# Expert numbers of all tiles in TensorE registers, tiles without a loop

**Profiler page.** The page is one execution under the profiler, slowest core; times in us unless marked ns, Lnnn a source line. Parts: engine busy times, 40 slices in busy tenths (PEclk is TensorE's granted clock), DMA queues, the critical chain, the costliest instruction groups (busy, mean ns, idle before and its releaser), DMA issues.

```text
span 568.3 us, 14401 instructions
## 1 busy us (share of the span) xinstructions
PE 502.4 (88%) x4952; PEld 339.3 (60%) x4953; DVE 394.1 (69%) x1038; ACT 190.3 (33%) x589; POOL 198.2 (35%) x302
## 2 busy tenths in 40 slices
PE   7997999999999999999989999998962999999910
PEld 7664756566666666666545666665531667888700
DVE  3798898999999999996623788888520244555425
ACT  2244333233333333333112555544000034555400
POOL 4001214202222222222223767762677025555520
PEclk9999999999999999999985999999985899999975
DMA  7999578887888888851179566500222134444249
GB/s 273 360 322 334 175 205 272 280 301 239 291 276 266 280 283 269 279 187 36 37 210 257 172 201 189 172 0 2 72 105 102 57 85 128 131 138 129 86 154 289
DMA packets 67296, 108.65 MB, mean 191 GB/s; under 512 B 8195, under 2 KB 49077, under 8 KB 67256
## 3 DMA queue, kind: packets, MB, share of 16 engines
q1 hardware_dynamic: 60840, 97.70, 54.3%
q0 software_dynamic: 3792, 8.43, 4.2%
q10 hardware_dynamic: 2624, 1.97, 1.1%
HBM read 85.31 MB, written 24.72 MB: 194 GB/s over the span
## 4 chain that ended last, share of the span: by engine, by line
PE 75%; issue 7%; DMA 7%; DVE 6%; ACT 3%; POOL 1%; SPq 1%; ACTq 0%; POOLq 0%; DVEq 0%
PE banks L1065 15%; PE banks L1041 14%; PE banks L1424 7%; DMA ring<-in_ctx_dram 4%; PE banks L1322 4%; PE banks L1436 4%; PE banks L1053 3%; PE banks L1379 3%; PE banks L1078 3%; PE banks L1000 2%; DVE ctxT L1529 2%; PE banks L1418 2%; PE banks L1181 2%; PE banks L1174 2%; PE banks L1197 2%
## 5 line engine op out<-in xcount | busy, mean ns | idle before, releaser
L1529 DVE STREAM_TRANSPOSE ctxT<-ring 128x832 f32<-128x832 f32 x128 | 121.7, 1008 | 4.8 <-DMA ring<-in_ctx_dram 4.8
L1041 PE MATMUL banks<-ctxT,qT_all 32*64 32x416 f32 (+2 forms) x2048 | 93.9, 498 | 2.1 <-issue 1.3
L1065 PE MATMUL banks<-ring,prob 128*64 128x256 f32 (+1 forms) x832 | 93.6, 381 | 0.7 <-ACT prob L795 0.7
L1065 PEld LDWEIGHTS banks<-ring,prob 128*64 128x64 f32 (+1 forms) x832 | 58.6, 137 | 31.5 <-issue 4.2
L1041 PEld LDWEIGHTS banks<-ctxT,qT_all 32*64 32x64 f32 x2048 | 56.4, 131 | 31.2 <-issue 14.1
L717 POOL DMA_INDIRECT expert_out<-prob,dest x47 | 46.2, 984 | 57.2 <-DVE prob L1892 35.9
L611 POOL TENSOR_TENSOR var<-mv,eps 128x1 f32<-128x1 f32 x32 | 6.3, 195 | 166.5 <-DVE mv L1574 114.4
L808 ACT ACTIVATE prob<-banks,negmax 128x416 f32<-128x416 f32 (+2 forms) x80 | 41.0, 530 | 30.3 <-DVE negmax L1551 30.3
L1424 PE MATMUL banks<-ring,ctxT 128*128 x188 | 48.9, 382 | 0.4 <-ACT ctxT L919 0.3
L1885 DVE TENSOR_TENSOR ctxT<-banks,ctxT 128x128 f32<-128x128 f32 x47 | 13.7, 291 | 41.4 <-ACT ctxT L922 35.9
L647 POOL TENSOR_TENSOR ctxT<-ctxT,k_mask 128x1088 f32<-128x1088 f32 x16 | 33.1, 2066 | 21.6 <-ACT ctxT L873 21.6
(11 more groups left out here) (245 smaller groups left out, 903.5 us busy)
## 6 DMA issues: line engine op xcount, KB each, us to landing
ring<-in_ctx_dram SPq DMA_DIRECT2D x48, 1024.0 KB
qT_all<-q_by_pair SPq DMA_DIRECT2D x56, 128.0 KB, 8.9
ctxT<-rows_by_expert SPq DMA_DIRECT2D x47, 129.0 KB
rows_by_expert<-blank SPq DMA_DIRECT2D x12, 387.0 KB, 3.8
mid<-stage SPq DMA_DIRECT2D x31, 128.0 KB, 2.3
ring<-in_ctx_dram SPq DMA_DIRECT2D x16, 130.0 KB
ctxT<-mid SPq DMA_DIRECT2D x16, 128.0 KB, 2.4
qT_all<-mid SPq DMA_DIRECT2D x16, 128.0 KB, 2.5
```

Of the source, the lines that this page charges most:

```text
L1041: last = pe.matmul(S[a][64 * b:64 * b + 64, 0:KW[a]], q_rep[mine, r, c, 64 * b:64 * b + 64], ctxT[mine, c, b, 0:KW[a]], start=c == 0, stop ...
L1065: last = pe.matmul(U[64 * b:64 * b + 64, 0:D], probT[0:rows, k, 64 * b:64 * b + 64], ring[0:rows, r, b, k, :], start=k == 0, stop=k == KT)
L1529: dve.transpose(ctxT[:, c].rearrange("p b (k j) -> p (b k) j", j=Q), ring[:, r].rearrange("p b k c -> p (b k) c")[:, :, columns(c):columns ...
```

**Old kernel.**

- time, median of 3 runs: 568.94 us (566.32 to 573.47)
- profiled execution: time, span: 569.99 us, 568.3 us
- mean granted TensorE clock: 0.945
- TensorE busy: 502.4 us (88%)
- VectorE busy: 394.1 us (69%)
- ScalarE busy: 190.3 us (33%)
- GpSimd busy: 198.2 us (35%)
- DMA: 108.65 MB, mean 191 GB/s

**Reference program.**

```python
logits = flat @ router_w.T                                  # flat: 2048 x 256
topk_scores, topk_idx = top_k(logits + router_bias, 2)
topk_scores = softmax(topk_scores, axis=-1)
combine = zeros((N, 16)).at[arange(N)[:, None], topk_idx].add(topk_scores)
hidden = silu(flat @ gate_proj[e]) * (flat @ up_proj[e])    # for each expert e, 128 wide
out = sum_e combine[:, e] * (hidden @ down_proj[e])
out = out + shared part
```

**Patch.** All 47 expert numbers are loaded into 47 registers by two instructions, behind the waits that stand ahead of tile 0. Every use takes its own register, and the loop over tiles is gone: TensorE's instructions for all tiles stand one behind the other. The programs of the other engines are as they were, loops included.

```diff
-            expert_now = [pe.alloc_register(f"expert_now{r}") for r in range(ROWS)]
-            expert_old = [pe.alloc_register(f"expert_old{r}") for r in range(2)]
-            def load_experts(round_):
-                pe.load(expert_now, experts_i[0:1, bass.ds(round_ * ROWS, ROWS)])
-            def next_experts(round_):
-                for old, now in zip(expert_old, expert_now[2:]):
-                    pe.reg_mov(old, now)
-                load_experts(round_)
-                up = [pe.snap(reg, min_val=0, max_val=NE - 1) for reg in expert_now]
-                return up, [pe.snap(reg, min_val=0, max_val=NE - 1) for reg in expert_old] + up[0:2]
+            expert_regs = [pe.alloc_register(f"expert{s}") for s in range(SLOTS)]
+            def load_experts():
+                for lo in range(0, SLOTS, 24):
+                    pe.load(expert_regs[lo:lo + 24], experts_i[0:1, 1 + lo:1 + min(lo + 24, SLOTS)])
             def expert_of(s):
-                return pe.value_load(experts_i[0:1, s + 1:s + 2], min_val=0, max_val=NE - 1)
+                return pe.snap(expert_regs[s], min_val=0, max_val=NE - 1)
...
-                    gate_up(s - 1, 1 - p, experts[0][r] if experts else expert_of(s - 1))
+                    gate_up(s - 1, 1 - p, expert_of(s - 1))
                 if back3:
-                    back(s - 3, 1 - p, experts[1][r] if experts else expert_of(s - 3), first=not back5)
+                    back(s - 3, 1 - p, expert_of(s - 3), first=not back5)
...
             pe.wait_ge(place_ready, 2)
+            load_experts()
             for s in range(ROWS):
                 turn(s, s, 0, True, s >= 1, s >= 2, s >= 3, False)
             turn(ROWS, 0, 1, back5=False)
-            for s in range(ROWS + 1, 2 * ROWS):
-                turn(s, s % ROWS, 1)
-            load_experts(1)
-            with pe.Fori(2, SLOTS // ROWS) as it:
-                experts = next_experts(it)
-                for r in range(ROWS):
-                    turn(it * ROWS + r, r, it, experts=experts)
-            for s in range(SLOTS // ROWS * ROWS, SLOTS + 3):
+            for s in range(ROWS + 1, SLOTS):
+                turn(s, s % ROWS, s // ROWS)
+            for s in range(SLOTS, SLOTS + 3):
                 turn(s, s % ROWS, s // ROWS, s < SLOTS, s < SLOTS + 1, s < SLOTS + 2)
```

More of the change, by code:

```diff
@@ L1437, in back, with turn @@
                     .then_inc(down_done, 1)
-            def turn(s, r, round_, ahead=True, back1=True, back2=True, back3=True, back5=True, experts=None):
+            def turn(s, r, round_, ahead=True, back1=True, back2=True, back3=True, back5=True):
                 p = r % 2
```

**Effect.** The edit cost 1.6% of the run time.

The changed kernel takes 577.96 us (median of 26 runs, 570.46 to 591.8), the kernel before 570.85 us (median of 26, 561.2 to 576.55). The ratio is 1.0162, with a 95% interval of 1.0121 to 1.0203: slower by about 9 us. (The ratio leaves disturbed runs of both kernels out, so it isn't the quotient of the two medians.)

The account below looks back on a forecast made before the run. TensorE was taken to set the pace in the expert tiles, busy 60.70 of 62.70 us. Removing 5.5 us and adding 1.5 us for the loads gave 4 us less: 565 us, range 561.5 to 569.5.

Parts of the forecast that it names:

- the price of the load: Ahead of the first tile, all exposed: 47 registers estimated at 1.5 us, from about 0.11 us per exposed load.
- single loads: Written-out tiles around the loop: two register loads each, making a tile 1.87 us, 0.23 over a loop tile.
- the prediction's upper bound: Load of 47 registers ahead of the first tile: 5.3 us if the price is paid per register.
- The gain: Expert tiles on TensorE: about 5.5 us removed from the path in all.
- loop edges: Tile loop: branch, register moves and a load of four registers, about 0.41 us each, 3.3 us for eight.
- did not take over: GpSimd's sends: 0.98 us each, over half its idle time waiting for VectorE's result, so it would not set the pace.
- the loop's pauses: Edges of the tile loop, about 0.41 us each, counted as time saved when removed.
- The prediction's way to a slower kernel: Expert tiles: straight-line code costs 8.3 us against 3.3 saved, loads per register, about 579 us; slower by over 2%: 0.04.

**Why the prediction was wrong.**

The prediction was 565 us, 4 us less than before, from 5.5 us gained and 1.5 us for the loads; the kernel became about 9 us slower (ratio 1.0162), and its 577.96 us lie above the end of the range, 569.5. That the ratio still stayed within 2%, which had been given a chance of 0.93, was luck: the change went the other way.

**The main cause is the exposed load of 47 registers.** TensorE's sequencer spends 5.85 and 5.44 us on the two load instructions while no product is left for TensorE to work on, and the idle time ahead of the first tile grows from 0.67 to 12.12 us. With the tile loop kept and just these loads put ahead of the tiles, the gap was 12.13 us and the kernel took 1.0212 times the time of before (1.0095 to 1.0329). With the tiles written out and the loads moved up into the shared part, the gap was 0.67 us and the ratio 0.9861 (0.9734 to 0.9988).

**The step that failed most is the price of the load.** The prediction took 0.11 us as the price of one exposed load, from how much longer a written-out tile with two single loads took than a tile of the loop, and 1.5 us for all, between 0.2 us (this price for each instruction) and 5.3 us (for each register). But what a load adds to a tile in which TensorE has products to work on isn't the price of an exposed one. The trace before had the loads' own durations: 0.302 us for a single load, most of which did not show in the tile's time, and 0.48 us for a load of four. In the changed kernel the loads took 11.3 us; even the prediction's upper bound was less than half of it. Its load of 24 registers took 5.85 us, 0.24 us a register. Where such a load began three elements further on in `experts_i`, at element 4 instead of 1, the 24 registers took 1.63 us, 0.07 us each. So the 11.3 us are the price of the loads as the change begins them, at elements 1 and 25; with the two long ones begun at 4 and 28, all loads took 3.95 us. Why the start matters was not shown.

**A term was missing: the clock.** TensorE stood still for 12 us, the granted clock fell (0.68 in the mean of the gap), and the first three tiles ran at 0.50. Tiles 0 to 3 took 7.43 us against 5.13, a loss of 2.30 us; with the loads moved up and the clock at 1.00 they took 4.75 us. The second trace of the changed kernel shows the same: 0.66 in the mean of the gap, 0.50 for the first tiles behind it.

**The gain was sized rightly for the one trace that was nearly free of the waits named below, and mostly did not arrive.** Predicted were 5.5 us, from loop edges and single loads. In the first trace of the changed kernel, tile 4 to tile 46 took 68.94 us against 74.00, 5.06 less, and the end 0.59 less; tiles follow each other every 1.62 us without an edge. In a second trace of the same kernel that stretch took 75.75 us, with nine waits ahead of the down product (5.1 us idle): slower than the loop. In the other three traces with written-out tiles and no pauses it took 73.11, 75.81 and 78.47 us. Such waits came 1 to 12 times in these five traces, and not once in three traces with the loop nor in two where TensorE was made to pause every fourth tile. So the loop's pauses, which the prediction had treated as pure loss, seem to have bought something. Pauses put back by hand did not pay: they cost about 1 us in every four tiles, and tiles 4 to 46 took 78.16 and 78.15 us.

**What held.** GpSimd, which sends each tile's result to DRAM, did not take over, although the page's chain now runs through its sends (7% of the span, 1% before): a send took 0.985 us as before, sends with nothing left to wait for came every 1.29 us at the end where tiles come every 1.62, and the last one started 1.4 us behind TensorE's last product in both kernels. The prediction's way to a slower kernel, that straight-line code itself is slow to arrive, fell in the form in which it was put: in the first trace 42 written-out tiles ran at the speed of the loop's body, and loads alone made the kernel slow. Its sum, about 579 us, came near the measured 577.96 by luck: it put the loss on the tiles and 5.3 us on the loads, where the gap and the low clock behind it took 11.45 + 2.30 us.

**What stays open.** Why signals come late when TensorE never pauses isn't settled. At such a moment ScalarE and VectorE started 1.06 and 1.26 us after TensorE's products had ended, and a register move of SyncE took 0.71 us instead of 0.03, so it isn't TensorE alone. Moves of 0.7 us stand in the four traces with 6 to 12 waits; in the other six the longest took 0.04 us. In the two traces with pauses ScalarE never stood over 0.3 us ahead of its copy of the hidden rows, where in the five with waits it stood up to 1.3 to 1.5 us: there the signals themselves were not late. Whether the recording of the profile takes part couldn't be told apart here. With the long loads begun at elements 4 and 28 the gap fell by 7.3 us, but the kernel did not become faster than the changed one (ratio 1.0252 to before, 1.0178 to 1.0326), in a trace with nine of these waits; how much of them each timed run had isn't known.

**What to carry to other kernels.**

Read what an instruction of the sequencer costs from its own record and not from how much longer a pipelined loop runs with it: here a cost that was mostly hidden came out whole when it was moved to where the engine had nothing else to do (a single load of 0.302 us added about 0.11 us in the tiles; the load of 24 stood ahead of them with its full 5.85 us, 0.24 us a register), and a lower granted clock, 0.50, came behind it. Put such loads into a wait that exists anyway (here one in the shared part). Starting the long ones at elements 4 and 28 made the loads shorter (3.95 us instead of 11.3), but by itself it did not make this kernel faster. Before a loop's edge is removed for its few tenths of a microsecond, ask what the pause lets through, and look at more than one trace of the new kernel.

**What the runs showed of the hardware that was not expected.**

- A register load's price depended on the element of `experts_i` at which it began: 24 registers took 5.85 us from element 1 and 1.63 us from element 4. Four took 1.00 us (median) from elements 1, 5, 9 and so on, ahead of the tiles, and 0.34 to 0.58 us from 4, 8, 12 and so on, in the loop. (The other long loads were 23 registers from element 25, 5.44 us, and 20 from element 28, 1.37 us; where `experts_i` itself lies in memory the traces do not show.)
- TensorE without any pause was mostly disturbed at regular distances: in a second trace of the changed kernel the waits stand at 478.85, 484.53, 490.21 us and so on, every 5.7 us, which is 3 tiles and the delay itself.
- Loads into registers that nothing reads did not run: they are not in the trace (14401 instructions, as without them), and such a kernel took 0.9988 of the time of before (0.9936 to 1.0040).
